# Attention masks: from products on TensorE to an addition on VectorE and a selection on GpSimd

## The chip, the cores and the metric

The kernel runs on one core of a Trainium2 chip. The metric is the device time of one execution in microseconds (us). Engines are written as in the profile: PE is TensorE (PEld its weight loads), DVE is VectorE, ACT is ScalarE, POOL is GpSimd, SP is SyncE, which here issues the transfers.

## What is computed

The reference is a decoder of two layers on x, 32 sequences of 128 positions with 128 features. Each layer has a self attention, a cross attention to a context of the same size, and a feed-forward part. Two of the attentions matter here, both with 16 heads.

```python
# layer 0, self attention: 16 heads of 8, queries x, keys x Wk, a causal mask
scores = q @ k.T + where(tril, 0, -1e30)      # 128 x 128 for each sequence and head
p = softmax(scores); out = (p @ v) ...
# layer 0, cross attention: 16 heads of 8, the mask is an input, one 128 x 128 for each sequence
scores = q @ k.T + mask_Bx1xSxS2[b]
```

The second cross attention (layer 1) has a mask on keys alone, which rides as rows of the products; nothing in it changes. The self attention of layer 1 has heads of 64 and is a function of its own.

## The kernel before

The program runs phase after phase: a setup, `narrow_attention` for the self attention of layer 0 ("self"), a projection, `narrow_attention` for the first cross attention ("cross0"), weights, feed-forward, rotary attention, `narrow_attention` for the second cross attention ("cross1"), router and experts. The profile calls the tiles of both cross attentions `cross_...`; cross0 runs from about 372 to 728 us of the span, cross1 from about 1535 to 1755 us.

`narrow_attention` treats the 32 sequences as 16 pairs. A group is four heads of one sequence, so a pair has 8 groups. Scores are computed twice for each group:

- pass A (`score_a`), queries down the partitions and keys along the free dimension, 128x512 in a bank of PSUM; VectorE takes the negated maximum of each row (L641 of the profile);
- pass B (`score_b`), turned: keys down the partitions. The maxima come in as three more rows of the product, so that ScalarE can take the exponential straight from PSUM (L538). The result `expT` goes as moving data into the products with the values (L741 in self, L749 in cross0) and, in self, with a table of ones for the sums (L744).

The mask enters both passes on TensorE. `mask_product` opens each group with a product of an identity and the mask, repeated for four heads: one bf16 product of 512 columns in self (L693), two of type fp32r (high part and rest) in cross0 (L697). The four score products of the group (L703) then add to it.

```python
if own:
    m = v["causal_t" if turned else "causal"][:].unsqueeze(1).to_broadcast([P, G, S])
    pe.matmul(..., identb[:], m, start=True, stop=False)
```

For cross0 both orientations of the mask are loaded for each pair (L407, one transfer each), rounded by ScalarE (L579), and the rest is taken on GpSimd (L486). Pass A of a pair waits for that (`mask_split`).

The order of the work is written out by hand: each engine walks the same steps t = 0 to 22, each cut into eight substeps u = 0 to 7, and does in substep u what its own list says. In step t, pass A handles pair t-3, group u; pass B and the exponential handle pair t-4, group u-1 (at u = 0 group 7 of pair t-5); products with values run at even u, two groups each, three groups behind. Pairs are pipelined: the projections of pair t, the maxima of pair t-3 and the output of pair t-5 share a step. Between the two passes, GpSimd splits the maxima of a sequence into three bf16 parts (`split_max`, L442 to L450), TensorE turns them (L765), ScalarE copies them and SyncE moves them into place (L362).

Two dependences matter for the prediction, both in self:

- pass A has two banks. `score_a` of group j waits until VectorE is done with group j-2.
- the sums of a sequence are inverted on VectorE (`invert`, L610), at u = 3 for the second sequence and at u = 7 for the first, each behind the maximum of its substep. The next products with values (`weigh`, at u = 4 and u = 0) wait for that, since they reuse the bank of the sums. `spread_out` (L759, TensorE) and `normalise` (L616, VectorE, at u = 1 and u = 5) follow it.

At u = 1 VectorE also normalises the input of pair t (L657) and, in cross0, adds the output of pair t-6 to x (`update`, L624 to L630).

Of the kernel before, what the change touches and what calls it, by code (L numbers as in the profile page):

```python
# [18 lines left out]
H = 16  # L19
# [121 lines left out]
def setup_phase(nc, a, v):  # L141

    with ExitStack() as c:
# [38 lines left out]
        def _(pool):  # L182
# [5 lines left out]
            pool.memset(v["causal_t"][:], 0.0).then_inc(masks_zero, 1)  # L188
            pool.wait_ge(masks_zero, 2)
# [4 lines left out]
            pool.affine_select(out=v["causal_t"][:], in_=v["causal_t"][:], compare_op=ALU.is_ge, fill=MASKED,  # L194
                               base=0, pattern=[[1, S]], channel_multiplier=-1).then_inc(masks_ready, 1)
# [33 lines left out]
def narrow_attention(nc, a, v, kind):  # L229
# [19 lines left out]
    with ExitStack() as c:  # L249
# [13 lines left out]
        negmax = sb("negmax", [P, 2, 2, H])  # L263
        mrest = sb("mrest", [P, H])
# [19 lines left out]
        if masked:  # L284
            mraw = sb("mraw", [P, 2, 2, W2])
            mask = sb("mask", [P, LANES, 2, 2, 2, S], F32R)
# [4 lines left out]
        ctx_loaded, mask_loaded = several("ctx_loaded", 4), several("mask_loaded", 2)  # L291
        stacked = several("stacked", LANES)
# [5 lines left out]
        a_ready, max_done, pool_msplit, mpart_ready = sem("a_ready"), sem("max_done"), sem("pool_msplit"), sem("mpart_ready")  # L298
        b_ready, exp_done, pv_done, o_copied = sem("b_ready"), sem("exp_done"), sem("pv_done"), sem("o_copied")
        recip_done, norm_done, spread_done = sem("recip_done"), sem("norm_done"), sem("spread_done")  # L300
# [5 lines left out]
        STACKED = 16 * (7 if kind == "cross1" else 6)  # L306
        STEPS = NP + 7
# [27 lines left out]
        def _(sp):  # L335
# [41 lines left out]
            for t in range(STEPS):  # L377
# [35 lines left out]
        def _(pool):  # L413
# [22 lines left out]
            def split_max(n, b):  # L436
                i = 2 * n + b
                whole, parts = negmax[:, n % 2, b, :], [mpart[:, b, H * k:H * k + H] for k in range(3)]
                pool.wait_ge(max_done, 4 * i + 4)
# [11 lines left out]

            for t in range(STEPS):
                if has(t - 4):
                    split_max(t - 4, 1)
                if kind != "cross0" and has(t):
                    pool.wait_ge(ln_done, 2 * (t + 1))
                    bias = v["L0_attn_bf" if own else "L1_xattn_bv"][:].unsqueeze(1).to_broadcast([P, 2, D])
                    xs = v["x"][:, 2 * t:2 * t + 2, :]
                    if own:
                        placed = xn[:, t % 2, :, :].rearrange("p b (d h) -> p b h d", h=H)  # L460
                        heads = xs.rearrange("p b (h d) -> p b h d", h=H)
                        pool.tensor_tensor(heads, heads, placed, ALU.add).then_inc(x_mid, 1)
                        pool.wait_ge(x_mid, t + 1)
                    pool.tensor_tensor(xs, xs, bias, ALU.add).then_inc(x_pre, 1)
                if has(t - 3):
                    split_max(t - 3, 0)
                if has(t):
                    part_of = lambda k: part[:, t % 2, :, k, :]
                    left = rest[:].rearrange("p (s t) -> p s t", s=2)
                    pool.wait_ge(part1, t + 1)  # L470
                    if t:
                        pool.wait_ge(part3, t)
# [5 lines left out]
                if t < LANES:  # L478
                    clear_keys(t)
                if t == LANES - 1:  # L480
                    set_tables()
# [1330 lines left out]
```

## Time and profile before

| what | value |
|---|---|
| median of 3 runs | 1953.67 us (1953.66 to 1955.98) |
| the profiled execution, its own time | 1949.28 us |
| its span | 1947.5 us |
| busy in the span: PE, PEld | 1595.1 us (82%), 1269.0 us (65%) |
| busy in the span: DVE, ACT, POOL | 1160.1 us (60%), 908.4 us (47%), 753.3 us (39%) |
| mean granted TensorE clock | 0.931 of full speed |

A share over the span is a mean over phases with different limits, so the phases have to be read one by one. PE busy time counts the modelled ends of matmuls; what a matmul takes from the engine is read from the start of one to the start of the next. The chain that ended last covers only the last phases of this kernel and says nothing of the two attentions.

### The profile page before, as it was taken

To read this page: it belongs to the slowest core of one execution; us is meant where nothing else is said; L and a number is where in the kernel's file an instruction comes from. 1 tells how busy PE (TensorE), PEld (TensorE's weight loads), DVE (VectorE), ACT (ScalarE), POOL (GpSimd) and SP (SyncE) were. 2 spreads that over 40 slices of the span, in tenths; PEclk is the share of its full clock that TensorE was granted. 3 is DMA by queue.
4 is the path that set the end of the run, shared out by engine and by line. 5 is a ranking of instruction groups with operands and counts; after the bars stand their busy time and mean duration, and the time that the engine had idled before them with its cause. 6 is when DMAs were issued, how large, how long until landed. Compare 5 with 4: busy or idle time off the path is not lost. (4 is left out here: it accounts for less than half of the span.)

```text
span 1947.5 us, 44516 instructions
## 1 busy us (share of the span) xinstructions
PE 1595.1 (82%) x15468; PEld 1269.0 (65%) x15468; DVE 1160.1 (60%) x2717; ACT 908.4 (47%) x2675; POOL 753.3 (39%) x1108
## 2 busy tenths in 40 slices
PE   1899998759999980095899999999999568874998
PEld 0576666636666650095788788888887456654998
DVE  5444543633444438965766766767776457666677
ACT  1455544624444430152466656556656546653332
POOL 3633320053233206423555555555555465523000
PEclk9999999869999995598999999999999779995999
DMA  4322220043323205300000000000000045420000
GB/s 108 101 84 84 75 76 12 6 117 86 101 82 98 86 3 179 108 1 1 1 1 2 0 0 0 0 0 0 0 0 1 25 132 141 133 71 1 12 16 16
DMA packets 80636, 95.52 MB, mean 49 GB/s; under 512 B 12030, under 2 KB 71646, under 8 KB 75112
## 3 DMA queue, kind: packets, MB, share of 16 engines
q1 hardware_dynamic: 79048, 88.58, 16.0%
q10 hardware_dynamic: 1440, 4.98, 0.7%
q8 instruction: 92, 1.51, 0.3%
q14 instruction: 56, 0.46, 0.1%
HBM read 71.07 MB, written 21.00 MB: 47 GB/s over the span
## 5 line engine op out<-in xcount | busy, mean ns | idle before, releaser
L641 DVE TENSOR_REDUCE cross_negmax<-cross_scoreA 128x4 f32<-128x512 f32 x256 | 175.9, 689 | 240.9 <-PE cross_scoreA L703 238.9
L1202 POOL TENSOR_TENSOR rot_kz<-rot_cosp,rot_sinp 64x256 f32<-64x256 f32 x256 | 195.7, 764 | 256.4 <-DVE rot_sinp L1295 246.8
L538 ACT ACTIVATE cross_expT<-cross_scoreB 128x512 f32<-128x512 f32 x256 | 151.8, 598 | 177.7 <-PE cross_scoreB L703 177.1
L1243 ACT ACTIVATE rot_probs<-rot_score,rot_negmax 128x128 f32<-128x128 f32 x512 | 181.3, 368 | 52.0 <-DVE rot_negmax L1303 51.6
L641 DVE TENSOR_REDUCE self_negmax<-self_scoreA 128x4 f32<-128x512 f32 x128 | 87.3, 684 | 140.4 <-PE self_scoreA L703 140.4
L1235 ACT COPY rot_pT<-rot_turn 128x512 f32<-128x512 f32 x128 | 75.2, 588 | 184.2 <-PE rot_turn L1380 182.7
L1212 POOL TENSOR_TENSOR rot_probs<-rot_probs,rot_inv 128x512 f32<-128x512 f32 x128 | 133.2, 1041 | 28.5 <-DVE rot_inv L1318 17.6
L1295 DVE SCALAR_TENSOR_TENSOR rot_cosp<-rot_q,v_L_attn_bq,v_rope_cos 128x256 f32<-128x256 f32 x128 | 61.8, 483 | 134.5 <-PE rot_k L898 130.8
L1371 PE MATMUL rot_score<-rot_kz,rot_qT 128*128 128x256 f32 x512 | 132.3, 381 | 0.0
L703 PE MATMUL cross_scoreA<-cross_ks,cross_qs 125*128 125x128 bf16 x1024 | 104.1, 226 | 21.7 <-DMA cross_ks<-mask_scratch 20.5
L703 PEld LDWEIGHTS cross_scoreA<-cross_ks,cross_qs 125*128 125x128 bf16 x1024 | 66.6, 101 | 67.6 <-issue 47.5
L697 PE MATMUL cross_scoreA<-cross_mask,v_ident_r 128*128 128x512 f32 x256 | 94.7, 452 | 18.6 <-POOL cross_mask L486 18.6
L1371 PEld LDWEIGHTS rot_score<-rot_kz,rot_qT 128*128 128x128 f32 x512 | 99.2, 194 | 10.1
L538 ACT ACTIVATE self_expT<-self_scoreB 128x512 f32<-128x512 f32 x128 | 77.0, 603 | 61.7 <-PE self_scoreB L703 61.7
L1243 ACT ACTIVATION_READ_ACCUMULATOR rot_probs<-rot_score,rot_negmax 128x1 f32 x512 | 105.4, 206 | 0.0
L703 PE MATMUL cross_scoreB<-cross_qs,cross_ks 128*128 128x128 bf16 x1024 | 101.7, 222 | 3.2 <-DMA cross_qs<-cross_mT 2.9
L473 POOL TENSOR_TENSOR cross_rest<-cross_qk,cross_part 128x512 f32<-128x512 f32 x32 | 37.1, 1160 | 152.1 <-ACT cross_part L571 151.9
L1303 DVE TENSOR_REDUCE rot_negmax<-rot_score 128x4 f32<-128x512 f32 x128 | 87.1, 681 | 13.3 <-PE rot_score L1371 13.3
L1639 DVE SCALAR_TENSOR_TENSOR v_x<-ex_y,v_gates,v_x 128x128 f32 (+1 forms) x256 | 78.1, 347 | 24.0 <-PE ex_y L1678 12.6
L697 PE MATMUL cross_scoreB<-cross_mask,v_ident_r 128*128 128x512 f32 x256 | 92.0, 441 | 0.0
L749 PE MATMUL cross_outb<-cross_expT,cross_vals 128*32 128x128 f32 x2048 | 82.7, 279 | 9.2 <-ACT cross_oS L508 9.2
L703 PEld LDWEIGHTS cross_scoreB<-cross_qs,cross_ks 128*128 128x128 bf16 x1024 | 63.1, 99 | 41.6 <-issue 35.9
(313 smaller groups left out, 4677.6 us busy)
## 6 DMA issues: line engine op xcount, KB each, us to landing
stack_scratch<-cross_part SPq DMA_DIRECT2D x32, 384.0 KB, 5.0
cross_qs<-stack_scratch SPq DMA_DIRECT2D x64, 192.0 KB
cross_ks<-stack_scratch SPq DMA_DIRECT2D x64, 192.0 KB
stack_scratch<-self_part SPq DMA_DIRECT2D x16, 384.0 KB, 4.6
self_qs<-stack_scratch SPq DMA_DIRECT2D x32, 192.0 KB
self_ks<-stack_scratch SPq DMA_DIRECT2D x32, 192.0 KB
bf_w_up<-in_L_ffn_up_weights SPq DMA_DIRECT2D x9, 512.0 KB, 4.0
bf_w_down<-in_L_ffn_down_weights ACTq DMA_DIRECT2D x9, 512.0 KB, 4.2
```

The costliest lines, as they stand in the source:

```text
L538: act.activation(expT[:, j % 4, :], scoreB[j % 2][:], ACT.Exp).then_inc(exp_done, 1)
L641: dve.tensor_reduce(to, scoreA[u % 2][:].rearrange("p (h k) -> p h k", h=G), AX.X, ALU.max, negate=True).then_inc(max_done, 1)
L697: pe.matmul(out[:].rearrange("p (h k) -> p h k", h=G), v["ident_r"][:], m, start=(k == 0), stop=False)
L703: mm = pe.matmul(out[:, i * S:(i + 1) * S], stationary[0:rows, n % LANES, h, b * S:(b + 1) * S], moving[0:rows, n % LANES, h, b * S:(b + 1 ...
L749: mm = pe.matmul(outb[SLOT * i:SLOT * i + SLOT, at:at + S], vals[:, n % LANES, b, head(g, i), :], expT[:, g, i * S:(i + 1) * S], start=(g ...
L1202: pool.tensor_tensor(kz[r, q, k, :, i, :], cosp[r, k % 2, 1, :].rearrange("p (b t) -> p b t", b=2), sinp[r, k % 2, 1, :].rearrange("p (b t ...
L1212: pool.tensor_tensor(pr, pr, inv[:, u % 4, :].unsqueeze(2).to_broadcast([P, G, S]), ALU.mult).then_inc(normed, 1)
L1235: act.copy(pT[:, u % 2, :], turnb[u % 2][:]).then_inc(pT_ready, 1)
L1243: act.activation(probs[:, k % 4, i * S:(i + 1) * S], scoreb[k % 2][:, i * S:(i + 1) * S], ACT.Exp, bias=negmax[:, k % 4, i:i + 1], accum_o ...
L1303: dve.tensor_reduce(negmax[:, k % 4, :], scoreb[k % 2][:].rearrange("p (h k) -> p h k", h=G), AX.X, ALU.max, negate=True).then_inc(max_don ...
L1371: mm = pe.matmul(out[:, i * W2:(i + 1) * W2], qT[:, p, j, b * S:(b + 1) * S], kz[:, p, j, b, :, :].rearrange("p h t -> p (h t)"), start=Fa ...
L1639: dve.scalar_tensor_tensor(x1, yb[i % 2][:, (2 * e + b) * D:(2 * e + b + 1) * D].unsqueeze(1), gate.rearrange("p a b -> p (a b)"), x1, ALU ...
```

## The change

- Pass A: `mask_product` is gone in self and cross0. The four score products of a group each start afresh. VectorE then adds the mask (the bf16 causal table in self, a fp32 tile in cross0) to the 128x512 scores and writes to a new SBUF tile `seen` (two buffers); a second instruction takes the negated maximum from `seen`, behind a semaphore. `score_a` now waits for the addition (`a_masked`) of group j-2.
- Pass B in self: `mask_product` is gone, the exponential is taken of unmasked scores, and GpSimd then sets what lies ahead of the causal line to zero in `expT` (`affine_select`, `keep_past`), one for each group. `weigh` waits for that (`kept`).
- Pass B in cross0 keeps its two mask products. Only the turned mask is rounded and split now, at half the size.
- GpSimd's list is laid out over the eight substeps in place of one block for each step.
- SyncE loads the turned mask, then waits for the maxima of three pairs before, then loads the other orientation straight to its tile. As many transfers as before, and the same bytes.
- The maximum in cross1 stays one instruction from PSUM.

```diff
@@ -403,9 +407,11 @@
-                    for i, name in enumerate(("mask_q", "mask_k")):
-                        sp.dma_start(mraw[:, n % 2, i, :].rearrange("p (b k) -> p b k", b=2),
-                                     a[name][:, 2 * n:2 * n + 2, :]).then_inc(mask_loaded[n % 2], 16)
+                    sp.dma_start(mraw[:, n % 2], a["mask_k"][:, 2 * n:2 * n + 2, :]).then_inc(mask_loaded[n % 2], 16)
+                    if has(n - LANES):
+                        sp.wait_ge(max_done, MAXES * (n - LANES + 1))
+                    sp.dma_start(mask_q[:, n % LANES], a["mask_q"][:, 2 * n:2 * n + 2, :]).then_inc(
+                        mask_q_loaded[n % LANES], 16)
@@ -449,42 +455,53 @@
+            def keep_past(n, j):
+
+                pool.wait_ge(exp_done, 8 * n + j + 1)
+                seen = expT[:, j % 4, :].rearrange("p (h q) -> p h q", h=G)
+                pool.affine_select(out=seen, in_=seen, compare_op=ALU.is_ge, fill=0.0, base=0,
+                                   pattern=[[0, G], [1, S]], channel_multiplier=-1).then_inc(kept, 1)
...
+                for u in range(8):
+                    e, j = second(t, u)
+                    if own and has(e):
+                        keep_past(e, j)
+                    if u == 0 and has(t - 4):
+                        split_max(t - 4, 1)
...
@@ -638,8 +654,18 @@
+                            if masked and u == 0:
+                                dve.wait_ge(mask_q_loaded[k % LANES], 16 * (k // LANES + 1))
+                            hidden = v["causal"][:] if own else mask_q[:, k % LANES, b, :]
+                            summed = seen[:, u % 2]
+                            dve.tensor_tensor(summed, scoreA[u % 2][:].rearrange("p (h k) -> p h k", h=G),
+                                              hidden.unsqueeze(1).to_broadcast([P, G, S]), ALU.add).then_inc(a_masked, 1)
+                            dve.wait_ge(a_masked, 8 * k + u + 1)
+                            dve.tensor_reduce(to, summed, AX.X, ALU.max, negate=True).then_inc(max_done, 1)
@@ -710,19 +733,19 @@
-                    if masked:
-                        pe.wait_ge(mask_split, n + 1)
                 if 8 * n + j >= 2:
-                    pe.wait_ge(max_done, 8 * n + j - 1)
-                mask_product(scoreA[j % 2], n, j // 4, False)
+                    pe.wait_ge(max_done if kind == "cross1" else a_masked, 8 * n + j - 1)
                 scores(scoreA[j % 2], qs, ks, ROWS_A, n, j, a_ready)
 
             def score_b(n, j):
+                if j == 0 and masked:
+                    pe.wait_ge(mask_split, n + 1)
...
-                mask_product(scoreB[j % 2], n, j // 4, True)
+                if masked:
+                    mask_product(scoreB[j % 2], n, j // 4)
                 scores(scoreB[j % 2], ks, qs, ROWS_B, n, j, b_ready)
@@ -731,7 +754,7 @@
-                pe.wait_ge(exp_done, 8 * n + j + 1)
+                pe.wait_ge(kept if own else exp_done, 8 * n + j + 1)
```

The order of VectorE in self, one step, from the end of u = 1 to u = 7. `self_xn` is the normalised input, `v_o_all` the output of `normalise`, `self_negmax` the maxima, `self_inv` the inverted sums. Before:

```order
L657 TENSOR_SCALAR self_xn<-v_x,v_rstd,v_shift 128x16x8 x2
L616 TENSOR_TENSOR v_o_all<-self_spreadb,self_raw 128x4x128
L641 TENSOR_REDUCE self_negmax<-self_scoreA 128x4 x2
L610 RECIPROCAL self_inv<-self_sumb 128x128
L641 TENSOR_REDUCE self_negmax<-self_scoreA 128x4 x2
L616 TENSOR_TENSOR v_o_all<-self_spreadb,self_raw 128x4x128
L641 TENSOR_REDUCE self_negmax<-self_scoreA 128x4 x2
L610 RECIPROCAL self_inv<-self_sumb 128x128
```

In the change, where L665 is the addition and L668 the maximum, as far as u = 5:

```order
L683 TENSOR_SCALAR self_xn<-v_x,v_rstd,v_shift 128x16x8 x2
L632 TENSOR_TENSOR v_o_all<-self_spreadb,self_raw 128x4x128
L665 TENSOR_TENSOR self_seen<-self_scoreA,v_causal 128x512
L668 TENSOR_REDUCE self_negmax<-self_seen 128x4
L665 TENSOR_TENSOR self_seen<-self_scoreA,v_causal 128x512
L668 TENSOR_REDUCE self_negmax<-self_seen 128x4
L626 RECIPROCAL self_inv<-self_sumb 128x128
L665 TENSOR_TENSOR self_seen<-self_scoreA,v_causal 128x512
L668 TENSOR_REDUCE self_negmax<-self_seen 128x4
L665 TENSOR_TENSOR self_seen<-self_scoreA,v_causal 128x512
L668 TENSOR_REDUCE self_negmax<-self_seen 128x4
L632 TENSOR_TENSOR v_o_all<-self_spreadb,self_raw 128x4x128
```

Every maximum has become a pair of instructions, and the inversions still stand behind the maxima of u = 3 and u = 7.

The order of GpSimd in self over most of a step. `v_x` rows add the residual, `self_mpart` and `self_mrest` rows are `split_max`, `self_rest` and `self_part` rows cut projections into bf16 parts. Before:

```order
L462 TENSOR_TENSOR v_x<-v_x,self_xn 128x256
L464 TENSOR_TENSOR v_x<-v_x,v_L_attn_bf 128x256
L442 TENSOR_SCALAR self_mpart<-self_negmax 128x16
L446 TENSOR_TENSOR self_mrest<-self_negmax,self_mpart 128x16
L448 TENSOR_SCALAR self_mpart<-self_mrest 128x16
L450 TENSOR_TENSOR self_mpart<-self_mrest,self_mpart 128x16
L473 TENSOR_TENSOR self_rest<-self_qk,self_part 128x512
L475 TENSOR_SCALAR self_part<-self_rest 128x2x256
L477 TENSOR_TENSOR self_part<-self_rest,self_part 128x2x256
L442 TENSOR_SCALAR self_mpart<-self_negmax 128x16
L446 TENSOR_TENSOR self_mrest<-self_negmax,self_mpart 128x16
L448 TENSOR_SCALAR self_mpart<-self_mrest 128x16
```

In the change, where L462 is the selection on the exponentials:

```order
L462 AFFINE_SELECT self_expT<-self_expT 128x512 x2
L479 TENSOR_TENSOR v_x<-v_x,self_xn 128x256
L481 TENSOR_TENSOR v_x<-v_x,v_L_attn_bf 128x256
L462 AFFINE_SELECT self_expT<-self_expT 128x512 x2
L448 TENSOR_SCALAR self_mpart<-self_negmax 128x16
L452 TENSOR_TENSOR self_mrest<-self_negmax,self_mpart 128x16
L454 TENSOR_SCALAR self_mpart<-self_mrest 128x16
L456 TENSOR_TENSOR self_mpart<-self_mrest,self_mpart 128x16
L462 AFFINE_SELECT self_expT<-self_expT 128x512
L490 TENSOR_TENSOR self_rest<-self_qk,self_part 128x512
L492 TENSOR_SCALAR self_part<-self_rest 128x2x256
L462 AFFINE_SELECT self_expT<-self_expT 128x512
```

Eight selections a pair stand between the old instructions, and no old instruction has changed its place towards another.

## Rows read from the trace of the kernel before

**Rows 1.** The windows view: one pair of self attention, one of the first cross attention. Columns are in the row.

```profile
202.92:220.07 17.15, 16.55 (x236) 11.95 (x234) 8.49 (x14) 8.78 (x18) 6.21 (x13) 1.00 0.28 79
541.70:560.82 19.12, 18.18 (x185) 12.02 (x184) 7.96 (x19) 8.45 (x20) 5.85 (x12) 1.00 0.32 92
```

**Rows 2.** TensorE in order of time, self attention: start us, us, engine, line, operation, count, [idle before].

```profile
79.51 0.43 PE L741 MATMUL self_outb<-self_expT,self_vals 128*32 128x128 f32 x8 [0.42 <-DVE self_inv L610]
...
202.92 0.38 PE L693 MATMUL self_scoreA<-v_causal,v_ident_bf 128*128 128x512 bf16 x1
203.14 0.39 PE L703 MATMUL self_scoreA<-self_ks,self_qs 125*128 125x128 bf16 x4
...
209.43 0.42 PE L741 MATMUL self_outb<-self_expT,self_vals 128*32 128x128 f32 x8 [0.19 <-DVE self_inv L610]
...
211.87 0.38 PE L693 MATMUL self_scoreA<-v_causal,v_ident_bf 128*128 128x512 bf16 x1
...
217.26 0.43 PE L741 MATMUL self_outb<-self_expT,self_vals 128*32 128x128 f32 x8 [0.41 <-DVE self_inv L610]
...
302.44 0.43 PE L741 MATMUL self_outb<-self_expT,self_vals 128*32 128x128 f32 x8 [0.42 <-DVE self_inv L610]
```

**Rows 3.** VectorE in order of time, self attention, the same step.

```profile
203.56 0.69 DVE L641 TENSOR_REDUCE self_negmax<-self_scoreA 128x4 f32<-128x512 f32 x1 [3.11 <-PE self_scoreA L703]
204.17 0.64 DVE L657 TENSOR_SCALAR self_xn<-v_x,v_rstd,v_shift 128x128 f32<-128x128 f32 x2
204.68 0.68 DVE L616 TENSOR_TENSOR v_o_all<-self_spreadb,self_raw 128x512 f32<-128x512 f32 x1
...
216.17 0.95 DVE L610 RECIPROCAL self_inv<-self_sumb 128x128 f32<-128x128 f32 x1
```

**Rows 4.** Groups of instructions by line: count | busy us, mean ns | idle before.

```profile
L919 DVE TENSOR_TENSOR bf_tmp<-bf_up,bf_w_up 128x512 f32<-128x512 f32 x18 | 33.8, 1918 | 5.6 <-DMA bf_w_up<-in_L_ffn_up_weights 5.6
...
L616 DVE TENSOR_TENSOR v_o_all<-self_spreadb,self_raw 128x512 f32<-128x512 f32 x32 | 21.9, 683 | 9.6 <-PE self_spreadb L759 9.6
...
L433 POOL TENSOR_SCALAR_AFFINE_SELECT self_spread<-self_spread 128x512 f32<-128x512 f32 x1 | 0.7, 726 | 0.0
```

**Rows 5.** TensorE in order of time, first cross attention, steady state.

```profile
541.70 0.71 PE L697 MATMUL cross_scoreA<-cross_mask,v_ident_r 128*128 128x512 f32 x2
542.25 0.40 PE L703 MATMUL cross_scoreA<-cross_ks,cross_qs 125*128 125x128 bf16 x4
...
548.09 0.72 PE L697 MATMUL cross_scoreA<-cross_mask,v_ident_r 128*128 128x512 f32 x2
...
553.96 0.41 PE L776 MATMUL cross_endb<-v_ident,cross_oS 128*128 128x128 f32 x2 [0.94 <-ACT cross_onT L528]
```

**Rows 6.** VectorE in order of time, first cross attention, the same step.

```profile
544.25 0.42 DVE L624 TENSOR_TENSOR v_x<-v_x,cross_endb 128x256 f32<-128x256 f32 x1 [0.88 <-PE cross_endb L843]
544.71 0.49 DVE L627 BATCH_NORM_STATS2 cross_stats<-v_x 128x6 f32<-128x128 f32 x2
...
545.82 0.68 DVE L641 TENSOR_REDUCE cross_negmax<-cross_scoreA 128x4 f32<-128x512 f32 x1
```

**Rows 7.** TensorE in order of time, the filling of the first cross attention.

```profile
411.74 1.19 PE L697 MATMUL cross_scoreA<-cross_mask,v_ident_r 128*128 128x512 f32 x2 [14.66 <-POOL cross_mask L486]
...
425.86 1.19 PE L697 MATMUL cross_scoreA<-cross_mask,v_ident_r 128*128 128x512 f32 x2 [3.38 <-POOL cross_mask L486]
...
443.84 0.69 PE L697 MATMUL cross_scoreA<-cross_mask,v_ident_r 128*128 128x512 f32 x2 [0.54 <-POOL cross_mask L486]
```

**Rows 8.** TensorE in order of time, second cross attention, which has no mask products.

```profile
1622.00 0.40 PE L703 MATMUL cross_scoreA<-cross_ks,cross_qs 125*128 125x128 bf16 x4 [0.94 <-DMA cross_ks<-mask_scratch]
```

**Rows 9.** TensorE in order of time, rotary attention, and the clock behind it (windows view).

```profile
927.76 0.39 PE L896 MATMUL rot_q<-rot_hT,v_wqT 128*128 128x256 f32 x1 [1.75 <-DVE rot_sinp L1295]
...
935.29 0.38 PE L896 MATMUL rot_q<-rot_hT,v_wqT 128*128 128x256 f32 x1 [2.42 <-DVE rot_hT L1327]
...
936.00:938.00 2.00, 2.00 (x11) 1.79 (x10) 0.57 (x2) 0.00 (x0) 1.01 (x2) 0.58 0.00 0
```

More of the change, by code:

```diff
@@ L263, in narrow_attention @@
         negmax = sb("negmax", [P, 2, 2, H])
+        seen = None if kind == "cross1" else sb("seen", [P, 2, G, S])
         mrest = sb("mrest", [P, H])
@@ L306, in narrow_attention @@
         STACKED = 16 * (7 if kind == "cross1" else 6)
+        MAXES = 8
         STEPS = NP + 7
@@ L450, in split_max @@
                 pool.tensor_tensor(parts[2], mrest[:], parts[1], ALU.subtract).then_inc(mpart_ready, 1)
-            for t in range(STEPS):
[L453 to L472, printed above, removed]
-                    pool.tensor_tensor(left, qk[:, t % 2, :, :], part_of(0), ALU.subtract).then_inc(pool_split, 1)
-                    pool.wait_ge(pool_split, 2 * t + 1)
-                    pool.tensor_scalar(part_of(1), left, 1.0, 0.0, ALU.mult, ALU.add).then_inc(pool_split, 1)
-                    pool.wait_ge(pool_split, 2 * t + 2)
-                    pool.tensor_tensor(part_of(2), left, part_of(1), ALU.subtract).then_inc(part3, 1)
[L478 to L481, printed above, removed]
-                n = t - 2
-                if masked and has(n):
-                    flat = lambda tile: tile.rearrange("p s b k -> p (s b k)")
-                    pool.wait_ge(mask_high, n + 1)
-                    pool.tensor_tensor(flat(mask[:, n % LANES, 1]), mraw[:, n % 2].rearrange("p s t -> p (s t)"),
-                                       flat(mask[:, n % LANES, 0].bitcast(F32)), ALU.subtract).then_inc(mask_split, 1)
@@ L640, in _ @@
                         to = negmax[:, k % 2, b, G * g:G * g + G] if own else negmax[:, k % 2, b, head(g, 0):head(g, 3) + 1:2]
-                        dve.tensor_reduce(to, scoreA[u % 2][:].rearrange("p (h k) -> p h k", h=G),
-                                          AX.X, ALU.max, negate=True).then_inc(max_done, 1)
+                        if kind == "cross1":
+                            dve.tensor_reduce(to, scoreA[u % 2][:].rearrange("p (h k) -> p h k", h=G),
+                                              AX.X, ALU.max, negate=True).then_inc(max_done, 1)
+                        else:
+                            if masked and u == 0:
[6 more added lines that the diff above has]
+                            dve.tensor_reduce(to, summed, AX.X, ALU.max, negate=True).then_inc(max_done, 1)
                     if u == 1 and masked and has(t - 6):
@@ L688, in front, with mask_product @@
                     pe.wait_ge(front_emptied, i)
-            def mask_product(out, n, b, turned):
-                if own:
-                    m = v["causal_t" if turned else "causal"][:].unsqueeze(1).to_broadcast([P, G, S])
-                    pe.matmul(out[:].rearrange("p (h k) -> p h k", h=G), identb[:], m, start=True, stop=False)
-                elif masked:
-                    for k in range(2):
-                        m = mask[:, n % LANES, k, int(turned), b:b + 1, :].to_broadcast([P, G, S])
-                        pe.matmul(out[:].rearrange("p (h k) -> p h k", h=G), v["ident_r"][:], m, start=(k == 0), stop=False)
+            def mask_product(out, n, b):
+                for k in range(2):
+                    m = mask[:, n % LANES, k, b:b + 1, :].to_broadcast([P, G, S])
+                    pe.matmul(out[:].rearrange("p (h k) -> p h k", h=G), v["ident_r"][:], m, start=(k == 0), stop=False)
             def scores(out, stationary, moving, rows, n, j, ready):
                 b, g = j // 4, j % 4
+                alone = not (masked and ready is b_ready)
                 for i in range(G):
@@ L704, in scores @@
                                    moving[0:rows, n % LANES, h, b * S:(b + 1) * S],
-                                   start=(kind == "cross1"), stop=(kind == "cross1" or i == G - 1))
+                                   start=alone, stop=(alone or i == G - 1))
                 mm.then_inc(ready, 1)
@@ L1751, in build_program @@
         keep("causal", [P, S], BF16)
-        keep("causal_t", [P, S], BF16)
         keep("ones", [P, SLOT])
```

53 lines of the change are left out of this document (43 added, 10 removed).

## Prediction

> **What bounds the two attentions now.** I read the windows view for each phase first, then each engine in order of time over one step, and last the fillings. A window is one pair wide, from `score_a` of u = 1 to the same of the next pair. In self that is 17.15 us, of which PE is busy 16.55, DVE 8.49 and POOL 6.21 [rows 1]. In cross0 it is 19.12, with PE busy 18.18, DVE 7.96 and POOL 5.85 [rows 1]. So PE is the bound of both, at full granted clock. The period in self holds from first to last: two products with values that waited for the same thing stand at 79.51 and 302.44, 13 periods apart, 222.93/13 = 17.15 [rows 2].
>
> The reader should also see what PE waits for in self, though the waits are small: 0.42 us (0.41 in the step shown) at u = 0 and 0.19 at u = 4, both for DVE's inversion of the sums [rows 2]. PE and DVE are thus already in step with each other there: `weigh` waits for an inversion, the inversion stands behind a maximum, and that behind pass A. In cross0 the one regular wait is 0.94, for a copy by ACT at u = 5 [rows 5].
>
> **What the masks cost on PE.** From the start of a mask product to the first score product is 0.22 us in self (202.92 to 203.14) [rows 2] and 0.55 in cross0 for its two (541.70 to 542.25) [rows 5]. Removed for each pair: 16 x 0.22 = 3.5 us in self, 8 x 0.55 = 4.4 us in cross0.
>
> **What the addition costs on DVE.** The trace has no such instruction. The nearest row is `normalise`, also 128x512 fp32 from PSUM and SBUF to SBUF: 0.68 [rows 4]. Far ends are 0.42 (a 128x256 of the same kind [rows 6]) and 1.92 (128x512 with both inputs in SBUF, in the weights phase, beside GpSimd work [rows 4]). I take 0.68, since form, size and source agree. The maximum from SBUF I keep at its 0.61 from start to start (203.56 to 204.17) [rows 3]. But the maximum depends on the addition. A dependent instruction starts 0.04 after the end of the one before it (0.42 long, next start 0.46 later [rows 6]), so the addition takes 0.72 of DVE's time. The Trainium skill (VectorE: DVE Perf Modes, section The DRAIN you can't avoid) says that a semaphore between chained operations costs nothing extra. By it the addition would take 0.61, and the sum below would come out 8.6 us lower, near 1880.
>
> **Self, walked through.** By sums alone PE would need 17.15 - 3.46 = 13.7 and DVE 8.49 + 8 x 0.72 = 14.25 for each pair. But the two alternate, and the additions lie in the loop between them while the mask products mostly do not. From `score_a` of u = 1, with the mask product gone:
> - 0.42 until DVE can start (203.14 to 203.56 [rows 2, 3]);
> - on DVE to the end of the inversion at u = 3: three additions at 0.72, three maxima at 0.61, input normalisation 0.51 (204.17 to 204.68), `normalise` 0.61, inversion 0.95 [rows 3]: 6.06;
> - 0.14 until PE starts `weigh` (216.17 + 0.95 to 217.26 [rows 2, 3]), then 2.44 of products to `score_a` of u = 5 (209.43 to 211.87 [rows 2]);
> - 0.42 again, and on DVE three additions, three maxima, `normalise` and inversion: 5.55;
> - 0.14, then 2.81 of products to the next u = 1 (217.26 to 202.92 + 17.15).
>
> The loop is 17.98 us long: 0.83 longer than now, in spite of a freer PE. PE would wait about 2.1 us before `weigh` at u = 4 and 2.4 at u = 0. Over 13 periods self gets **10.8 us slower**. The first and last steps I cost at nothing: pass A alone is in one, pass B alone in the others, and a few tenths of mask products fall against a few tenths of inversions. POOL: a selection of 128x512 fp32 took 0.73 [rows 4], so 8 x 0.73 + 6.21 = 12.1 of 18.0 us. It is hidden, as a group is weighed two substeps or more after its exponential. The tightest is group 5, whose selection stands behind the first two cuts of the projections at u = 5. In the walk it ends over 1 us before `weigh` at u = 0 asks for it. If that cover went, `weigh` would wait for POOL at the same place as for the inversion, so only the excess would count.
>
> **cross0, walked through.** Pass A's masks go, pass B's stay. PE then needs 19.12 - 4.40 = 14.7 for a pair, its wait of 0.94 kept, as that hangs on pass B. DVE: 7.96 + 8 x 0.72 = 13.7, below that. The one long stretch is u = 1, where x is updated: the update starts when its product is there (2.0 after `score_a`), takes 1.57 with the normalisation (544.25 to 545.82 [rows 6]), and then comes the addition of group 2, done at about 4.3, while `score_a` of group 4, which asks for it, stands at 4.7 (548.09 - 541.70 less three groups' masks [rows 5]). Nothing else in a step is closer than that by more than a tenth. No inversion of a bank's sums holds `weigh` here, so the loop of self does not form. Gain 4.40 x 14 steady steps = **61.6 us**.
>
> Filling: PE waited 14.66, 3.38 and 0.54 for GpSimd's split of the mask before the first three pairs [rows 7]; pass A no longer needs it. The third wait and the second vanish: 3.9. Of the first only its last part goes, 1.3 us (what the split takes), as clearing the value slots on GpSimd ends just before and ACT's copy waits for that. With 16 groups' masks, 8.8, that is **14.0 us**. The mask transfers are as many as before. SP's new wait is for maxima of a pair finished a step earlier, so what is queued behind it (the turned maxima at u = 6) is not held.
>
> **Sum.** +10.8 - 61.6 - 14.0 = -64.8. Against the profiled execution's 1949.28 that is 1884.5. The median of the runs shown lies 4.4 above that execution, so I predict 1953.67 - 64.8 = **1889 us**.
>
> **Rivals.**
> 1. *No loop in self* (12%). If DVE ran ahead, for example because a short addition (0.42) or an earlier `score_a` took the lag away, self would go to DVE's sum, 14.25: 2.9 x 13 = 38 us gained in place of 10.8 lost, 1840 us. For it: DVE is half idle now. Against it: PE already waits for the inversion in every pair.
> 2. *The clock falls in self* (15%). Before u = 0 PE would stand idle for some 2.4 us. In the rotary phase the clock stayed up behind a wait of 1.75 us, but behind one of 2.42 it fell: 0.58 on average from 936 to 938, with 0.5 as the lower level, 1.2 of 2.4 GHz [rows 9]. If it fell in every pair, the 2.81 us of products behind the wait would take twice as long: up to +2.8 x 13 = 36, 1925 us. In a third of the pairs it gives 1901. Against it: self keeps PE busy for 13 of 18 us, the rotary stretch much less. The Trainium skill (TensorE: Matmul & The Clock Gate, section HAM oscillation) describes a kernel in which a regular wait drops the clock in every tile; that is the upper case.
> 3. *cross0 gets a new wait* (11%): the stacked queries and keys, or the turned maxima, come too late for a shorter step. cross1, with the same transfers, no mask products and so the shortest step, waits 0.94 for them in a pair [rows 8]. At 1 to 1.5 us a pair cross0 gives back 14 to 21: 1903 to 1910.
> 4. *Slower* (5%): DVE's additions in self are stretched by GpSimd, which now works in SBUF for two thirds of each pair. The 1.92 us of the weights phase [rows 4] is such a price. At it six additions put 7.4 us on the loop: 25.4 us a pair, +107, and the kernel ends at 1954 + 107 - 76 = 1985. It decides from an addition of about 1.5 us on. Against it: the addition has one input in PSUM and only a narrow one in SBUF, as `normalise` had one in each, at 0.68.
>
> **Numbers.** Forecast 57% (its own range 1875 to 1903), rivals 12, 15, 11 and 5%. For 8 in 10, I leave out rivals 1 and 4 and take in 2 and 3 nearly whole, with the cheaper dependent addition at the low end and some of an addition of 0.42 (six times 0.26 less: 1869): 1860 to 1926. A difference of 0.2% (3.9 us) is about what a measurement of this kernel can tell. All cases but rival 4 are faster by far more: faster 0.94, same 0.01, slower 0.05.
>
> **What would show it.** In the profile after: self at 18.0 us a pair with `weigh` waiting about 2 us for the inversion in each half; the addition near 0.68 and the maximum 0.72 behind its start; selections near 0.73, and nobody waiting for them; granted clock 1.00 in self; cross0 at 14.7 us a pair; its third pair's pass A some 14 us earlier after its start. Wrong would be a period in self below 17.2 or above 19, `weigh` released by GpSimd, or cross0 above 15.5.

## The result and the profile after

| | before | after |
|---|---|---|
| median of 4 runs of each, us | 1953.66 (1952.04 to 1955.98) | 1929.46 (1923.6 to 1932.15) |
| ratio, with its 95% interval | | 0.9871 [0.9846, 0.9896] |
| the profiled execution, its span | 1949.28, 1947.5 | 1930.19, 1928.5 |
| last `spread_out` of self starts | 335.53 | 375.56 |
| last update of x in cross0 starts | 727.36 | 701.56 |
| from there to the end of the span | 1220.1 | 1226.9 |

The change gained 24 us where 65 were forecast, and 1929 lies just above the range of 1860 to 1926. By phase, in the profiled executions: self +40.0 (forecast +10.8), cross0 -65.8 (forecast -75.6), everything behind them +6.8 (forecast 0). In the windows view the cross0 pair keeps full clock, at 15.18 us, and the self pair does not, at 20.01 us:

```profile
191.00:211.01 20.01, 15.04 (x218) 11.53 (x219) 14.19 (x23) 8.50 (x19) 11.01 (x22) 0.91 0.25 69
554.77:569.95 15.18, 14.20 (x170) 10.19 (x167) 13.10 (x28) 8.14 (x20) 5.32 (x12) 1.00 0.41 116
204.00:206.00 2.00, 2.00 (x6) 1.09 (x5) 0.00 (x0) 0.51 (x1) 0.01 (x1) 0.50 0.19 57
```

The third line is a stretch of 2 us of the same self pair: granted clock 0.50, the lower level, 1.2 GHz. What stands ahead of it is seen in TensorE in order of time (columns as in [rows 2]):

```profile
191.00 0.41 PE L837 MATMUL self_frontb<-v_ident,self_xn 128*128 128x128 f32 x2 [0.32 <-ACT self_vals L534]
...
193.83 0.43 PE L764 MATMUL self_outb<-self_expT,self_vals 128*32 128x128 f32 x8 [1.97 <-DVE self_inv L626]
...
196.27 0.39 PE L726 MATMUL self_scoreA<-self_ks,self_qs 125*128 125x128 bf16 x4
...
202.35 0.43 PE L764 MATMUL self_outb<-self_expT,self_vals 128*32 128x128 f32 x8 [2.30 <-POOL self_expT L462]
...
203.38 2.08 PE L809 MATMUL self_frontb<-v_L_attn_Wv,self_hT 128*128 128x512 f32 x2
205.24 1.76 PE L782 MATMUL self_spreadb<-self_inv,self_spread 128*128 128x128 f32 x8
206.84 0.39 PE L726 MATMUL self_scoreA<-self_ks,self_qs 125*128 125x128 bf16 x4
...
209.12 1.12 PE L809 MATMUL self_frontb<-v_L_attn_Wv,self_hT 128*128 128x512 f32 x2
```

The two waits of [rows 2], 0.41 and 0.19 us, have become 2.30 and 1.97. After the 1.97 the way from `weigh` to `score_a` took 2.44 us (193.83 to 196.27), as at full clock before. After the 2.30 it took 4.49 (202.35 to 206.84) in place of 2.81: the value product needs 2.08 us, and 1.12 further on, where the clock is back. The release of the 2.30 is put down to GpSimd. VectorE's inversion had ended at 202.21, though, 0.14 ahead of `weigh`, and 0.14 is what [rows 2, 3] have between an inversion and the `weigh` behind it; the experiments decide this below.

The transposition of the normalised input (L837) shows the period. From 109.54 to 293.88 us its starts are 20.01, 20.01 and 21.43 us apart, over and over: 184.34/9 = 20.48. The last of each three has the clock fall behind both waits. The same rows before are 17.22 apart (the 17.15 of the prediction, over 13 periods, takes in steps at the end that have no projections left).

VectorE in order of time, over the pair's first half:

```profile
207.27 0.69 DVE L665 TENSOR_TENSOR self_seen<-self_scoreA,v_causal 128x512 f32<-128x512 f32 x1 [3.79 <-PE self_scoreA L726]
207.99 0.69 DVE L668 TENSOR_REDUCE self_negmax<-self_seen 128x4 f32<-128x512 f32 x1
208.60 1.05 DVE L683 TENSOR_SCALAR self_xn<-v_x,v_rstd,v_shift 128x128 f32<-128x128 f32 x2
209.51 0.68 DVE L632 TENSOR_TENSOR v_o_all<-self_spreadb,self_raw 128x512 f32<-128x512 f32 x1
210.11 0.68 DVE L665 TENSOR_TENSOR self_seen<-self_scoreA,v_causal 128x512 f32<-128x512 f32 x1
...
212.74 0.95 DVE L626 RECIPROCAL self_inv<-self_sumb 128x128 f32<-128x128 f32 x1
```

The dependent maximum starts 0.72 behind the addition, as priced, and the next instruction 0.61 behind the maximum. One term is off: the two instructions that normalise the input take 0.91 from start to start (208.60 to 209.51), where [rows 3] have 0.51.

The groups of the new instructions (count | busy us, mean ns | idle before):

```profile
L665 DVE TENSOR_TENSOR self_seen<-self_scoreA,v_causal 128x512 f32<-128x512 f32 x128 | 87.0, 680 | 86.5 <-PE self_scoreA L726 86.5
...
L462 POOL TENSOR_SCALAR_AFFINE_SELECT self_expT<-self_expT 128x512 f32<-128x512 f32 x128 | 80.4, 634 | 135.1 <-ACT self_expT L555 133.3
```

Finally TensorE in cross0, at the places that answer to [rows 5]:

```profile
568.68 0.44 PE L799 MATMUL cross_endb<-v_ident,cross_oS 128*128 128x128 f32 x2
568.96 0.39 PE L726 MATMUL cross_scoreA<-cross_ks,cross_qs 125*128 125x128 bf16 x4
569.16 0.71 PE L719 MATMUL cross_scoreB<-cross_mask,v_ident_r 128*128 128x512 f32 x2
...
575.04 0.41 PE L799 MATMUL cross_endb<-v_ident,cross_oS 128*128 128x128 f32 x2 [0.98 <-ACT cross_onT L545]
```

### The profile page after: what moved, and what is told of

The parts are those of the page before. It is cut to its first block and busy times, and to the rows that moved or that the text cites. A ratio compares the mean times of both kernels' runs of the same rounds, so it can differ in the third digit from the quotient of the medians.

```text
span 1928.5 us, 43875 instructions
## 1 busy us (share of the span) xinstructions
PE 1517.2 (79%) x14956; PEld 1240.4 (64%) x14956; DVE 1333.7 (69%) x2973; ACT 901.1 (47%) x2675; POOL 821.3 (43%) x1234
## 5 line engine op out<-in xcount | busy, mean ns | idle before, releaser
L665 DVE TENSOR_TENSOR self_seen<-self_scoreA,v_causal 128x512 f32<-128x512 f32 x128 | 87.0, 680 | 86.5 <-PE self_scoreA L726 86.5
L462 POOL TENSOR_SCALAR_AFFINE_SELECT self_expT<-self_expT 128x512 f32<-128x512 f32 x128 | 80.4, 634 | 135.1 <-ACT self_expT L555 133.3
L658 DVE TENSOR_REDUCE cross_negmax<-cross_scoreA 128x4 f32<-128x512 f32 x128 | 87.6, 689 | 68.8 <-PE cross_scoreA L726 66.8
L726 PE MATMUL cross_scoreA<-cross_ks,cross_qs 125*128 125x128 bf16 x1024 | 104.5, 228 | 34.2 <-DMA cross_ks<-mask_scratch 23.7
L764 PE MATMUL self_outb<-self_expT,self_vals 128*32 128x128 f32 x1024 | 59.4, 303 | 64.3 <-DVE self_inv L626 36.9
L665 DVE TENSOR_TENSOR cross_seen<-cross_scoreA,cross_mask_q 128x512 f32<-128x512 f32 x128 | 87.8, 686 | 30.3 <-PE cross_scoreA L726 30.1
L726 PEld LDWEIGHTS cross_scoreA<-cross_ks,cross_qs 125*128 125x128 bf16 x1024 | 76.8, 102 | 48.7 <-issue 20.1
L668 DVE TENSOR_REDUCE self_negmax<-self_seen 128x4 f32<-128x512 f32 x128 | 87.8, 686 | 4.4
```

The source lines that it names most:

```text
L462: pool.affine_select(out=seen, in_=seen, compare_op=ALU.is_ge, fill=0.0, base=0, pattern=[[0, G], [1, S]], channel_multiplier=-1).then_inc ...
L658: dve.tensor_reduce(to, scoreA[u % 2][:].rearrange("p (h k) -> p h k", h=G), AX.X, ALU.max, negate=True).then_inc(max_done, 1)
L665: dve.tensor_tensor(summed, scoreA[u % 2][:].rearrange("p (h k) -> p h k", h=G), hidden.unsqueeze(1).to_broadcast([P, G, S]), ALU.add).the ...
L668: dve.tensor_reduce(to, summed, AX.X, ALU.max, negate=True).then_inc(max_done, 1)
L726: mm = pe.matmul(out[:, i * S:(i + 1) * S], stationary[0:rows, n % LANES, h, b * S:(b + 1) * S], moving[0:rows, n % LANES, h, b * S:(b + 1 ...
```

## The experiments

**Theory.** The additions lie in the loop between pass A, VectorE's inversion and `weigh`. That loop, and not the sum of any engine's work, sets the pair of self, and the waits that it makes let the clock fall as well. **Rivals.** The waits are GpSimd's, whose selections `weigh` is now released by; or the clock falls in self because TensorE has less work, waits or not; or the loss is not in self. Each kernel below was timed against the kernel before on the same chip, and none leaves out part of the computation. "Pair" is the mean distance of the input's transpositions in steady state, "clock" that of 105 to 250 us of the span, "end" the start of the last `spread_out` of self. The numbers are those of the experiments.

| kernel | us, median | ratio, 95% interval | pair | waits of `weigh` | clock | end |
|---|---|---|---|---|---|---|
| before | 1953.66 | 1 | 17.22 | 0.41, 0.19 | 1.00 | 335.53 |
| the change | 1929.46 | 0.9871 [0.9846, 0.9896] | 20.48 | 2.30, 1.97 | 0.89 | 375.56 |
| 1. both causal masks on TensorE | 1882.42 | 0.9641 [0.962, 0.9663] | 17.22 | 0.42, 0.19 | 1.00 | 336.25 |
| 2. pass A's on TensorE | 1871.24 | 0.957 [0.9546, 0.9595] | 16.28 | 0.84, 0.34 | 1.00 | 320.85 |
| 3. pass B's on TensorE | 1903.48 | 0.9751 [0.9728, 0.9775] | 18.78 | 1.97, 0.92 | 0.96 | 357.66 |
| 4. idle products | 1906.52 | 0.9753 [0.9732, 0.9774] | 18.37 | filled | 1.00 | 354.57 |
| 5. inversions early | 1863.58 | 0.9542 [0.9524, 0.956] | 15.74 | 0.97, 0.65 to 0.88 | 1.00 | 312.94 |
| 6. pass A's on TensorE, early | 1862.7 | 0.9538 [0.9519, 0.9556] | 15.82 | 0.54, 0.19 | 1.00 | 315.29 |
| 7. both on TensorE, early | 1884.25 | 0.966 [0.9639, 0.9682] | 17.12 | 0.33, 0.19 | 1.00 | 333.65 |
| 8. inversions earlier still | 1855.11 | 0.9506 [0.9477, 0.9534] | 15.20 | none | 1.00 | 305.82 |
| 9. pass A's, early, cuts later | 1861.45 | 0.954 [0.9511, 0.9569] | 15.83 | 0.54, 0.19 | 1.00 | 313.90 |

**1. Both causal masks of self as products again, cross0 as in the change.** The edit is the sum of the next two.

> Both causal masks of self are products on TensorE again, no addition and no selection there; the first cross attention as in the change. Prices the two attentions apart. Loop theory (self loses 40 us by the alternation of VectorE and TensorE, cross0 gains 67): self back at 17.15 us a pair, its phase about 40 us shorter than in the change, so about 1930 - 40 = 1889. Rival (the loss in self comes from elsewhere in the kernel, e.g. GpSimd's new list): self stays above 19 us a pair.

Measured 1882.4, with self as before (its end at 336.25) and 322.2 us from there to the last update of x, against 391.8 before. So cross0 alone gains 69.6 us of span, and what is lost is in self.

**2. Pass A's mask product back, the selection kept.**

```diff
+                if own:
+                    pe.matmul(scoreA[j % 2][:].rearrange("p (h k) -> p h k", h=G), identb[:],
+                              v["causal"][:].unsqueeze(1).to_broadcast([P, G, S]), start=True, stop=False)
                 scores(scoreA[j % 2], qs, ks, ROWS_A, n, j, a_ready)
...
-                        if kind == "cross1":
+                        if not masked:
```

> Self: pass A's mask a product on TensorE again and the maximum straight from PSUM; pass B keeps the selection on GpSimd. Loop theory: without additions on VectorE the loop is short again, TensorE is the bound at 17.15 - 8 x 0.22 = 15.4 us a pair, nobody waits long for the selection, granted clock 1.00: 5 x 13 = 65 us below the change, about 1865. GpSimd theory (the selection in front of the products with values is what TensorE waits for): self stays near 20 us a pair and the kernel near 1930, with waits for self_expT of about 2 us in each pair.

Measured 1871.2: the selection on GpSimd is a gain of its own, 11 us against kernel 1, and the additions are what costs. The 16.28 us a pair are 0.94 under kernel 1's, about half of the 8 x 0.22 = 1.76 of products taken away (0.22 each [rows 2]); `weigh` waits 1.18 in place of 0.61, and what else of the rest went where was not followed up.

**3. The addition kept, pass B's mask product back, no selection.**

```diff
-                    if own and has(e):
-                        keep_past(e, j)
...
+                elif own:
+                    pe.matmul(scoreB[j % 2][:].rearrange("p (h k) -> p h k", h=G), identb[:],
+                              v["causal_t"][:].unsqueeze(1).to_broadcast([P, G, S]), start=True, stop=False)
...
-                pe.wait_ge(kept if own else exp_done, 8 * n + j + 1)
+                pe.wait_ge(exp_done, 8 * n + j + 1)
```

> Self: pass A by addition and maximum as in the change, pass B's mask a product on TensorE again, no selection. Loop theory: the loop through six additions is untouched, so 18 us a pair if the clock stays up and 20 if it falls; the kernel between 1898 and 1930. Also the input normalisation on VectorE goes back from 1.05 to 0.64 for its two, if GpSimd's selections stretched it. GpSimd theory: the wait goes with the selection, self at or below 17.2 us a pair, about 1887.

Measured 1903.5, with no work of GpSimd on the exponentials at all. TensorE in order of time:

```profile
201.75 0.43 PE L768 MATMUL self_outb<-self_expT,self_vals 128*32 128x128 f32 x8 [0.92 <-DVE self_inv L627]
...
210.27 0.43 PE L768 MATMUL self_outb<-self_expT,self_vals 128*32 128x128 f32 x8 [1.97 <-DVE self_inv L627]
...
211.44 2.08 PE L813 MATMUL self_frontb<-v_L_attn_Wv,self_hT 128*128 128x512 f32 x2
...
229.86 0.43 PE L768 MATMUL self_outb<-self_expT,self_vals 128*32 128x128 f32 x8 [1.97 <-DVE self_inv L627]
230.87 1.12 PE L813 MATMUL self_frontb<-v_L_attn_Wv,self_hT 128*128 128x512 f32 x2
```

Each pair has the same wait of 1.97, but only every other one loses its clock behind it. The pairs are 17.97 and 19.60 us long in turn. The 17.97 is the loop as the prediction walked it (17.98), with neither a fall nor a selection beside it; the fall costs 1.6. The normalisation of the input takes 0.51 here, also as in [rows 3]:

```profile
196.92 0.64 DVE L684 TENSOR_SCALAR self_xn<-v_x,v_rstd,v_shift 128x128 f32<-128x128 f32 x2
197.43 0.68 DVE L633 TENSOR_TENSOR v_o_all<-self_spreadb,self_raw 128x512 f32<-128x512 f32 x1
```

**4. The change, with TensorE kept busy through the waits:** eight products into the bank that `weigh` is about to overwrite, ahead of its waits for the inversion and the selection.

```diff
-                pe.wait_ge(kept if own else exp_done, 8 * n + j + 1)
                 if g == 0 and 2 * n + b:
                     pe.wait_ge(o_copied, 2 * n + b)
+                    for _ in range(8 if own else 0):
+                        pe.matmul(outb[:].rearrange("p (h k) -> p h k", h=G), identb[:],
+                                  v["causal"][:].unsqueeze(1).to_broadcast([P, G, S]), start=True, stop=True)
+                pe.wait_ge(kept if own else exp_done, 8 * n + j + 1)
```

> The change, plus eight 512-column bf16 products into the bank outb that are overwritten unread, put in front of the two waits for the inverted sums in each pair of self (1.7 us of work in gaps of about 2 us). Clock theory: the granted clock in self stays at 1.00 and the loop falls to 17.98 + 0.4 (the stretched normalisation) = 18.4 us a pair, 2.1 x 13 = 27 us below the change, about 1903. Rival (the clock's fall costs nothing, as it falls on work that is waited out anyway): clock up, but 20 us a pair as before, about 1930.

Measured 1906.5, more work and 23 us less. Windows view of one pair, and TensorE and VectorE in order of time:

```profile
197.50:215.87 18.37, 17.16 (x235) 11.87 (x235) 14.18 (x23) 8.49 (x19) 11.01 (x22) 1.00 0.26 74
```

```profile
206.72 1.90 PE L760 MATMUL self_outb<-v_causal,v_ident_bf 128*128 128x512 bf16 x8 [0.17 <-ACT self_raw L521]
208.84 0.43 PE L767 MATMUL self_outb<-self_expT,self_vals 128*32 128x128 f32 x8 [0.22 <-POOL self_expT L462]
...
209.85 1.12 PE L812 MATMUL self_frontb<-v_L_attn_Wv,self_hT 128*128 128x512 f32 x2
```

```profile
213.45 1.05 DVE L683 TENSOR_SCALAR self_xn<-v_x,v_rstd,v_shift 128x128 f32<-128x128 f32 x2
214.37 0.68 DVE L632 TENSOR_TENSOR v_o_all<-self_spreadb,self_raw 128x512 f32<-128x512 f32 x1
```

The value product behind the wait takes 1.12 and the clock is 1.00. So the falls of the change cost 20.48 - 18.37 = 2.11 us a pair. Its own trace gives nearly the same: 4.49 - 2.81 = 1.68 behind the 2.30 in each pair, and 21.43 - 20.01 = 1.42 more in every third. What is left over kernel 3's undisturbed pair, 18.37 - 17.97 = 0.40, is the normalisation, 0.92 here against 0.51. By its mean it is at 0.39 us for one where GpSimd selects nothing (before, kernels 1 and 3) and 0.59 where it does (the change, kernels 2 and 4).

**5. The inversions ahead of the addition of their substep.** Same work, another order on VectorE.

```diff
+                    if own and u == 3 and has(t - 5):
+                        invert(t - 5, 1)
+                    if own and u == 7 and has(t - 4):
+                        invert(t - 4, 0)
                     k = t - 3
...
-                        if u == 3 and has(t - 5):
-                            invert(t - 5, 1)
...
-                        if u == 7 and has(t - 4):
-                            invert(t - 4, 0)
```

> The changed kernel, with the two inversions of self put ahead of the addition of their substep (u = 3 and u = 7) in place of behind its maximum; the same work. Loop theory (the inversion stands behind an addition and a maximum that it does not need): each half of a pair loses 0.72 + 0.61 from the path, so a pair is 18.37 - 2.66 = 15.7 us where the clock holds (18.37 is the pair of the kernel with idle products), `weigh` waits well under 1.5 us, the granted clock in self stays at 1.00 and the kernel is at 1906.5 - 13 x 2.66 = 1872. Rival A (the clock falls in self whenever the masks are off TensorE, since it is too little busy): 17.5 a pair or more, clock under 0.95, 1895 or above. Rival B (GpSimd's selections take over as the wait as soon as the inversion is early): `weigh` is released by self_expT, 17 us a pair or more, 1888 or above.

Measured 1863.6 at 15.74 us a pair, 2.63 under kernel 4 (forecast 2.66), with no idle product. The pair was met; the kernel came out 8 below its number, as self's end lies 41.6 earlier than kernel 4's and 13 pairs are 34.2 of it, the rest falling to the filling and the end. TensorE in order of time:

```profile
205.57 0.43 PE L764 MATMUL self_outb<-self_expT,self_vals 128*32 128x128 f32 x8 [0.97 <-DVE self_inv L626]
```

Moving the inversion moved `weigh`, although the selections keep their places in GpSimd's list. GpSimd was not what the 2.30 waited for. The trace of the change says so too. These are all its selections from 196 to 203 us, of groups 4, 5, 6 and 7:

```profile
197.59 0.63 POOL L462 TENSOR_SCALAR_AFFINE_SELECT self_expT<-self_expT 128x512 f32<-128x512 f32 x1 [3.21 <-ACT self_expT L555]
...
200.01 0.63 POOL L462 TENSOR_SCALAR_AFFINE_SELECT self_expT<-self_expT 128x512 f32<-128x512 f32 x1
...
201.72 1.22 POOL L462 TENSOR_SCALAR_AFFINE_SELECT self_expT<-self_expT 128x512 f32<-128x512 f32 x2
```

The `weigh` at 202.35 is that of group 4, and the selection it asks for had ended at 198.22, over 4 us before.

The clock is 1.00 here with every mask of self off TensorE, so less work on TensorE alone does not bring it down. Kernel 3 is the nearest to compare: TensorE is busy for 121.1 of the 145 us there and for 123.8 here, but there its longest regular wait is 1.97 and not 0.97, and there the clock falls.

**6. Pass A's product back and the inversions early** (edits 2 and 5).

> The causal mask of pass A of self as a product again, the selection on GpSimd kept, cross0 as in the change, and the inversions early as in the kernel before it. Its base took 1871 at 16.28 us a pair, with waits of 0.84 (inversion) and 0.34 (a copy by ScalarE) in one. If the inversion is the only regular wait left, the pair loses the 0.84 and is near 15.4, 11 us in all: 1860. If the copy by ScalarE or the selection takes its place, the pair stays at 15.9 or above and the kernel at 1866 to 1871.

Measured 1862.7, between the two, and the same as kernel 5: once the inversions are early, it makes no difference here whether pass A's mask is an addition or a product. The wait for the inversion went and one put down to the selection came, 0.54 at u = 0 (`weigh` at 206.63). That label is wrong again: the selection of group 4, which this `weigh` asks for, had ended at 204.15.

**7. Both products back and the inversions early** (edits 1 and 5).

> Both causal masks of self on TensorE again as in the kernel before, cross0 as in the change, inversions early. Its base took 1882 at 17.22 us a pair with waits of 0.42 and 0.19 for inversions. Here TensorE is the bound, so only these waits can go: 16.6 a pair, 8 us in all, 1874.5. It also tells how much an early inversion is worth without the change: if it came out under 1870, the inversion and not the masks would be the matter.

A miss: 1884.3 and 17.12 a pair, where 16.6 was expected; nothing is gained on kernel 1. TensorE in order of time:

```profile
198.79 0.43 PE L771 MATMUL self_outb<-self_expT,self_vals 128*32 128x128 f32 x8 [0.33 <-issue]
...
208.17 0.43 PE L771 MATMUL self_outb<-self_expT,self_vals 128*32 128x128 f32 x8 [0.19 <-ACT self_raw L522]
```

The old waits of 0.42 and 0.19 stood in front of others nearly as long. The order of the inversions was thus harmless while the masks were on TensorE. It is the change that makes it cost: 66 us with the additions and the selections in place (the change against kernel 5), and 9 with the selections alone (kernel 2 against 6).

**8. The inversions another substep earlier** (edit 5 with u == 2 and u == 6).

> The changed kernel with the inversions of self one substep further ahead: before the additions of u = 2 and u = 6. The kernel with them before those of u = 3 and u = 7 took 1863.6 at 15.74 us a pair, with waits of 0.88 and 0.97 for the inversion. Loop theory: both waits go, and what remains is VectorE's own sum, 14.25 + 0.4 for the stretched normalisation of the input = 14.65, near 15.0 with small waits for banks: 13 x 0.75 = 10 less, 1854. Rival (the sums are not ready so early, VectorE waits for them and the additions behind are late): `score_a` waits for self_seen by over 0.8 in a pair, 15.7 or above, 1863 or more.

Measured 1855.1 at 15.20 a pair: the loop theory's number. VectorE and TensorE in order of time:

```profile
198.79 0.95 DVE L626 RECIPROCAL self_inv<-self_sumb 128x128 f32<-128x128 f32 x1
199.66 0.63 DVE L669 TENSOR_TENSOR self_seen<-self_scoreA,v_causal 128x512 f32<-128x512 f32 x1
```

```profile
200.43 0.38 PE L726 MATMUL self_scoreA<-self_ks,self_qs 125*128 125x128 bf16 x4 [1.20 <-DVE self_seen L669]
```

`weigh` no longer waits for an inversion. TensorE waits for banks instead (1.20 and 0.24), and VectorE, busy for 135 of 145 us (105 to 250), is the bound. Its median is the lowest of all, 95% of the time before. Kernel 5, timed on another chip, has an interval that overlaps with its own.

**9. Kernel 6 with GpSimd's first two cuts of the projections behind the selection of group 5.**

```diff
-                    if u == 5 and has(t):
+                    if u == (6 if own else 5) and has(t):
                         part_of = lambda k: part[:, t % 2, :, k, :]
```

> As the kernel with pass A's causal mask on TensorE and early inversions (1862.7 at 15.82 us a pair, where `weigh` waits 0.54 and 0.19 for the selection), with GpSimd's first two cuts of the projections put behind the selection of group 5 in place of ahead of it. If the place in GpSimd's list is the cause of the 0.54, `weigh` at u = 0 waits no more for the selection: 15.3 us a pair, 7 less, 1856. If the exponentials are too late anyway, the wait stays over 0.4 and the kernel at 1862.

Measured 1861.5: the wait of 0.54 stayed, and so did the pair. TensorE and ScalarE in order of time:

```profile
205.23 0.43 PE L767 MATMUL self_outb<-self_expT,self_vals 128*32 128x128 f32 x8 [0.54 <-issue]
```

```profile
204.06 0.60 ACT L555 ACTIVATE self_expT<-self_scoreB 128x512 f32<-128x512 f32 x1 [0.51 <-PE self_scoreB L726]
204.55 0.58 ACT L521 COPY self_raw<-self_outb 128x512 f32<-128x512 f32 x1
```

The place in GpSimd's list was not the cause, and the profile names nobody. `weigh` asks for three things here. The selections of groups 4 and 5 had ended by 203.41 and the inversion at 204.11, but ScalarE's copy of the bank ends at 205.13, 0.10 before `weigh` starts. In kernel 6 the copy ends at 206.53, 0.10 before `weigh` as well. So it is that copy, behind an exponential, that most likely holds `weigh` in both; it was not moved in a run of its own.

## Why the prediction was wrong

The step that failed is the choice between the forecast and rival 2, the price of a wait of 2.4 us in front of `weigh` at u = 0. The forecast took it at its own length, with "granted clock 1.00 in self", and gave the fall of the clock 15%, on the ground that self keeps TensorE busy for 13 of 18 us. The chip did the latter: the clock fell behind the 2.30 in each pair and behind the 1.97 in every third. That cost 2.11 us a pair (kernel 4), 27 us in all, most of the 40 between 1889 and 1929. The rival's own number, 1925, is 4 below the result, but in part by luck: it priced the falls at 36 us, not 27, and had none of the misses named below. The row that should have weighed more was there [rows 9]: a wait of 2.42 with the clock at 0.58 behind it.

Point by point:

- *The loop in self.* Right, and to a hundredth: 17.97 where nothing disturbs it (kernel 3) against 17.98. The half from `score_a` of u = 5 to `weigh` at u = 0 takes 6.08 (196.27 to 202.35), walked as 0.42 + 5.55 + 0.14 = 6.11. Rival 1, no loop, is what kernel 8 has once the inversions are out of the way: 15.20 a pair, not the 14.25 of VectorE's bare sum.
- *The addition and the maximum.* Sized right: 0.68 long, 0.72 from start to start. The Trainium skill (VectorE: DVE Perf Modes, section The DRAIN you can't avoid) says of eight copies in a row that a semaphore behind each costs nothing extra. For this pair the trace does not agree: the maximum starts 0.72 behind the addition it depends on (207.27 to 207.99), while the addition that needs nothing of the `normalise` ahead of it, also 0.68 long, starts 0.60 behind it (209.51 to 210.11).
- *Input normalisation.* Mis-sized: carried over at 0.51, it measured 0.91, 0.40 us a pair and 5 in all. GpSimd's selections stretch it, since only the kernels with them show it. Rival 4 was this mechanism at the wrong instruction: the additions stayed at 0.68. The Trainium skill (SBUF — State Buffer, section Who interferes with whom) says that this form, with scalar operands, can contend with GpSimd in its two-port modes, and an operation on two tensors only with both of them in SBUF. The trace agrees on both: 0.39 to 0.59 us for the one, and 0.68 for an addition with one input in PSUM.
- *Selections.* 0.63 in place of 0.73, and hidden, as forecast. That `weigh` shows GpSimd as its releaser would have counted as a sign of error; kernel 5, and the end of the selection it asks for at 198.22, show that the label was wrong.
- *cross0.* Right in kind; the mask product was mis-sized. Forecast 0.55 a group and 14.7 a pair, measured 3.95 saved a pair, 0.49 a group, and 15.18. `score_a` used to follow the transposition at 546.19 by 0.75 with the masks between; now it follows by 0.28 (568.68 to 568.96), so 0.47 is saved and not 0.55. I read that as the start of the scores' weight loads, formerly under the mask product. 14 x 0.45 = 6.3 of the 9.8 missing. The other 3.5 were not followed up: from the end of self to the last update of x, with the same code, the change took 326.0 us and kernels 1 to 9 took 322.2 to 325.8. The wait for ScalarE at u = 5 stayed (0.98). No new regular wait came, so rival 3 did not occur.
- *Everything behind.* 6.8 us more than before in the profiled execution, with unchanged code. Kernels 1 to 9, with the same code there, have 1218.6 to 1226.3 beside the 1220.1 before and 1226.9 after. In cross1 waits for transfers make up 23.7 us against 20.5. What makes them vary stays open.

The sum, redone with these: 10.8 + 27.4 + 5.2 is 43.4 for self against 40.0 measured; the 3.4 too many must lie in the first and last steps, which the forecast costed at nothing, and were not followed up. With the measured 40.0, -65.8 and +6.8 it closes on the 19 us between the spans.

Open: why the same wait of 1.97 us lets the clock fall in one pair and not in the next. Regular waits of up to 1.20 (kernel 8, before `score_a`) never did in the steady pairs of self or cross0.

## What to carry to other kernels

Where two engines hand work back and forth, walk the loop instruction by instruction. An operation taken off the busier engine and put into the loop can cost more than it frees, even if the other engine is half idle. Then look for what else stands in that loop without having to: two lines moved ahead were worth 66 us here, and nothing with the masks of self as products (kernel 7). And price a regular TensorE wait of some 2 us twice, as itself and with the work behind it at half the clock, wherever the trace shows one fall behind such a wait.

## What was not expected of the hardware

- The clock fell behind waits of 1.97 to 2.30 us recurring within pairs of which TensorE was busy for three quarters (15.04 of 20.01). The Trainium skill (TensorE: Matmul & The Clock Gate, section HAM oscillation) describes a kernel that loses its clock in every tile through a regular wait; the trace agrees, with 0.50 from 204 to 206 us behind the 2.30. Eight idle products in each wait, 1.9 us of them, made the kernel 23 us faster.
- A releaser can be named wrongly. The inversion ended at 202.21 and a selection of group 6, which `weigh` does not ask for, within 0.2 us of it; the profile put `weigh` down to the selection. The 0.14 from the inversion's end was the better sign, and better still is to look up which selection the code waits for.
